# Own layers with both halves of the activations in one 512-column matmul, and a ring of eight weight slots

## What was changed

The high and low activations move into one buffer, in which each batch's 256 high and 256 low columns lie side by side. In the own layers one 512-column matmul multiplies the high weights by both halves, into a whole PSUM bank per unit: high by high lands in its first half, high by low in its second. A 256-column matmul adds low by high to the first half. VectorE then adds both halves to the residual in two instructions per tile, where it had two in layer 0 and one in layer 2. Raw weights get eight slots; the masks are merged in place in them, so the merge buffer is gone, and of a pair's 16 merges 11 stand in VectorE's program in the shared layer 1 (before: 8) and 5 in layer 2 (before: 8). GpSimd reloads the residual from the input for the next pair, where layer 0 before added high and low activations. The staging of the next pair's input moves to the low-rank buffer.

```diff
-        act_hi = [sb(f"act_hi{s}", [P, KT * N], F32R) for s in range(2)]
-        act_lo = [sb(f"act_lo{s}", [P, KT * N], F32R) for s in range(2)]
+        act = [sb(f"act{s}", [P, KT * 2 * N], F32R) for s in range(2)]
...
-        raw = sb("raw", [P, RING * UNIT], F32)
+        raw = sb("raw", [P, RAW * UNIT], F32)
...
-        merged = sb("merged", [P, RING * UNIT], F32)
-
-        stage = merged
...
+        stage = lora_b_raw
...
+            def own_products(s, ks, k_wait=None):
+                j, b = s // PAIR, s % PAIR
+                both = banks[s]
+                main = both[:, 0:TOKENS]
                 for k in ks:
...
-                    nc.tensor.matmul(out_ap, hi, x_hi, start=(k == 0), stop=False)
-                    nc.tensor.matmul(out_ap, hi, x_lo, start=False, stop=False)
-                    last = nc.tensor.matmul(out_ap, lo, x_hi, start=False, stop=(close and k == KT - 1))
+                    hi, lo = weights(s, k)
+                    x = (k * PAIR + b) * 2 * TOKENS
+                    nc.tensor.matmul(both, hi, act[0][:, x:x + 2 * TOKENS], start=(k == 0), stop=False)
+                    last = nc.tensor.matmul(main, lo, act[0][:, x:x + TOKENS], start=False, stop=(k == KT - 1))
...
+            def sum_main(p, layer, o, first=False):
+                own_tile_done(p, layer, o)
+                r = by_batch(tile(resid, o))
                 if layer == 0:
...
+                    nc.vector.tensor_tensor(r, own_sum(o % OWN_BANKS, 0), r, ALU.add).then_inc(main_summed, 1)
                 else:
                     nc.vector.scalar_tensor_tensor(
...
+                        r, own_sum(o % OWN_BANKS, 0), bias[:, (layer - 1) * OT + o:(layer - 1) * OT + o + 1],
+                        r, ALU.add, ALU.add).then_inc(main_summed, 1)
+
+            def sum_cross(p, layer, o):
+
+                dve.wait_ge(main_summed, PHASE_TILES * p + layer // 2 * OT + o + 1)
+                r = by_batch(tile(resid, o))
+                nc.vector.tensor_tensor(r, own_sum(o % OWN_BANKS, 1), r, ALU.add).then_inc(tile_drained, 1)
...
+            def layer2(p):
+                base = PHASE_UNITS + OWN_UNITS
+                for n in range(OT - 2):
+                    merged_lo(p, RING + 2 * n)
+                    sum_main(p, 2, n)
+                    merged_lo(p, RING + 2 * n + 1)
+                    sum_cross(p, 2, n)
+                    result_lo(p, 2, n)
+                    if n < 5:
+                        merge(p, 11 + n)
```

More of the change, by code:

```diff
@@ L43 @@
 UNIT = KT * P
+RAW = 8
 RING = 4
@@ L135, in tile, with by_batch, halves, act_hi @@
             return buf[:, bass.ds(o * N, N)]
-        def slot(buf, s):
+        def by_batch(ap):
+            return ap.rearrange("p (b n) -> p b n", b=PAIR)
+        def halves(s, o):
+            return act[s][:, o * 2 * N:(o + 1) * 2 * N].rearrange("p (b h n) -> p b h n", b=PAIR, h=2)
+        def act_hi(s, o):
+            return halves(s, o)[:, :, 0, :]
+        def act_lo(s, o):
+            return halves(s, o)[:, :, 1, :]
+        def own_sum(j, half):
+            return own_banks[j][:, :].rearrange("p (b h n) -> p b h n", b=PAIR, h=2)[:, :, half, :]
+        def raw_slot(buf, u):
+            s = u % RAW
+            return buf[:, s * UNIT:(s + 1) * UNIT]
+        def slot(buf, u):
+            s = u % RING
             return buf[:, s * UNIT:(s + 1) * UNIT]
@@ L150, in _, with load_unit @@
         def _(sp):
-            def after_split(p, u):
+            def load_unit(p, u, j, buf, src):
                 sp.wait_ge(w_ready, PAIR_UNITS * p + u + 1)
[L155 to L162, removed]
+                sp.dma_start(raw_slot(buf, j), src).then_inc(raw_loaded[j % RAW], 16)
             def pick(table, i):
@@ L169, in load_lora @@
                 sp.wait_ge(lora_ready, 2 * p + half + 1)
+                if half == 0:
+                    sp.wait_ge(act_ready, PAIR_TILES * p + KT)
                 for b in range(PAIR):
@@ L223, in _, with next_residual @@
         def _(pool):
-            pool.sem_inc(results_stored, 1)
+            def next_residual(p, o):
+                pool.wait_ge(stored[o], 16 * (p + 1))
+                pool.dma_start(tile(resid, o), x[bass.ds((p + 1) * KT + o, 1), :, :].rearrange(
+                    "a p n -> (a p) n")).then_inc(resid_loaded[o], 16)
             pool.dma_start(coeff_sb[:, :], coeff).then_inc(consts_loaded, 16)
@@ L228, in _ @@
             for o in range(OT):
-                pool.wait_ge(w_ready, OWN_UNITS + o + 1)
-                pool.dma_start(slot(w2_sb, o), w2[o, :, :]).then_inc(w2_loaded, 16)
+                pool.wait_ge(w_ready, RAW + RING + o + 1)
+                pool.dma_start(w2_sb[:, o * UNIT:(o + 1) * UNIT], w2[o, :, :]).then_inc(w2_loaded, 16)
             with pool.Fori(0, PAIRS - 1) as p:
-                with pool.Fori(0, OT) as o:
+                for o in range(OT):
                     pool.wait_ge(tile_drained, PAIR_TILES * p + o + DRAINED0 + 3 * OT + 1)
@@ L236, in _ @@
                     pool.dma_start(out[bass.ds(p * OT + o, 1), :, :].rearrange("a p n -> (a p) n"),
-                                   tile(resid, o)).then_inc(stored, 16)
-                pool.wait_ge(stored, 16 * OT * p + 16 * OT)
-                pool.sem_inc(results_stored, 1)
-        @block.scalar
[L243 to L253, removed]
+                                   tile(resid, o)).then_inc(stored[o], 16)
@@ new lines, in _, with wait_loaded, weight_hi, sign @@
+                    if o >= 2:
+                        next_residual(p, o - 2)
+                for o in range(OT - 2, OT):
+                    next_residual(p, o)
+        @block.scalar
+        def _(act_e):
+            def wait_loaded(p, u):
+                act_e.wait_ge(raw_loaded[u % RAW], 16 * (PAIR_GROUPS * p + u // RAW + 1))
+            def weight_hi(p, u):
+                wait_loaded(p, u)
+                act_e.wait_ge(units_done, PAIR_UNITS * p + u + 1)
+                nc.scalar.activation(slot(w_hi, u), raw_slot(raw, u), ACT.Copy).then_inc(w_hi_ready, 1)
+            def sign(p, m):
+                wait_loaded(p, PHASE_UNITS + m)
+                nc.scalar.activation(raw_slot(raw, m), raw_slot(raw_mask, m), ACT.Copy,
@@ L254, in sign, with merged_hi @@
                                      scale=2.0, bias=-1.0).then_inc(sign_ready, 1)
[L256 to L260, removed]
+            def merged_hi(p, m):
+                act_e.wait_ge(merged_ready, OWN_UNITS * p + m + 1)
+                act_e.wait_ge(units_done, PAIR_UNITS * p + PHASE_UNITS + m + 1)
+                nc.scalar.activation(slot(w_hi, m), raw_slot(raw, m), ACT.Copy).then_inc(w_hi_ready, 1)
@@ L262, in result_hi @@
             def result_hi(p, layer, o):
-                act.wait_ge(tile_drained, PAIR_TILES * p + layer * OT + o + DRAINED0 + 1)
-                nc.scalar.activation(tile(act_hi[(layer + 1) % 2], o), tile(resid, o),
+                act_e.wait_ge(tile_drained, PAIR_TILES * p + layer * OT + o + DRAINED0 + 1)
+                nc.scalar.activation(act_hi((layer + 1) % 2, o), by_batch(tile(resid, o)),
                                      ACT.Copy).then_inc(act_hi_ready, 1)
             def first_hi(k):
-                act.wait_ge(first_loaded[k], 16)
@@ L278, in lora_hi @@
+                nc.scalar.activation(act_hi(0, k), by_batch(tile(stage, k % STAGE)), ACT.Copy).then_inc(
+                    act_hi_ready, 1)
             def lora_hi(p, half, scale):
-                act.wait_ge(lora_loaded, 16 * PAIR * (1 + 2 * STACK) * (2 * p + half + 1))
+                act_e.wait_ge(lora_loaded, 16 * PAIR * (1 + 2 * STACK) * (2 * p + half + 1))
                 for b in range(PAIR):
@@ L283, in lora_hi @@
                                          ACT.Copy, scale=scale).then_inc(lora_hi_ready, 1)
[L285 to L319, removed]
+            def h_hi(p, half):
+                act_e.wait_ge(h_summed, 2 * p + half + 1)
+                nc.scalar.activation(lora_h[:, :], banks[LORA_BANK], ACT.Copy).then_inc(h_hi_ready, 1)
+            def layer0(p):
+                for n in range(OT - 2):
+                    weight_hi(p, RING + 2 * n)
+                    weight_hi(p, RING + 2 * n + 1)
+                    result_hi(p, 0, n)
+                for n in range(OT - 2, OT):
+                    weight_hi(p, RING + 2 * n)
+                    result_hi(p, 0, n)
+                    weight_hi(p, RING + 2 * n + 1)
@@ new lines, in layer1 @@
+            def layer1(p):
+                base = OWN_UNITS
+                lora_hi(p, 0, LORA_SCALE[1])
+                sign(p, 0)
+                sign(p, 1)
+                weight_hi(p, base + 4)
+                sign(p, 2)
+                sign(p, 3)
+                weight_hi(p, base + 5)
+                sign(p, 4)
+                weight_hi(p, base + 6)
+                h_hi(p, 0)
+                sign(p, 5)
+                weight_hi(p, base + 7)
+                sign(p, 6)
+                for o in range(RING):
```

(236 more changed lines are left out.)

157 lines of the change are left out of this document (58 added, 99 removed).

## The computation

```python
# x: (8, 256, 1024)
x = x + einsum('bsi,boi->bso', x, W0[ids0])                              # layer 0: a weight per batch
x = x + einsum('bti,oi->bto', x, W1) + b1 + lora(x, A1[ids1], B1[ids1]) * 2   # layer 1: shared weight
x = x + einsum('bsi,oi->bso', x, W2) + b2 \
      + einsum('bsi,bio->bso', x, 2 * mask - 1) * coeff[:, None, None]   # layer 2: a mask per batch
x = x + einsum('bsd,od->bso', x, W3) + b3 + lora(x, A3[ids3], B3[ids3])  # layer 3: shared weight
```

## The kernel as it stood

| | before |
|---|---|
| timed runs, median of 3 | 787.01 us (785.88 to 787.50) |
| span of the profiled execution, first to last instruction | 784.1 us |
| TensorE matmul busy | 766.3 us (98%), 4992 matmuls |
| TensorE weight load busy | 704.6 us (90%) |
| VectorE busy | 536.2 us (68%) |
| ScalarE busy | 362.6 us (46%) |
| granted TensorE clock, mean | 0.999 |
| DMA | 131.24 MB, mean 167 GB/s |
| chain that ended last, by engine | PE 94%, DMA 2%, SyncE's queue 1%, DVE 1% |

### One profiled run, no edit

The page is one execution under the profiler, slowest core; times in us unless marked ns, Lnnn a source line. Parts: engine busy times, 40 slices in busy tenths (PEclk is TensorE's granted clock), DMA queues, the critical chain, the costliest instruction groups (busy, mean ns, idle before and its releaser), DMA issues.

```text
span 784.1 us, 14165 instructions
## 1 busy us (share of the span) xinstructions
PE 766.3 (98%) x4992; PEld 704.6 (90%) x4992; DVE 536.2 (68%) x593; ACT 362.6 (46%) x426; POOL 19.7 (3%) x40
## 2 busy tenths in 40 slices
PE   2999999999999999999999999999999999999998
PEld 2998889988999889998899988999889998899886
DVE  5767779854586687975457667897456775799631
ACT  5435457541354455743234445664324444576410
POOL 1011000001000000000100000000010000000000
PEclk9999999999999999999999999999999999999999
DMA  7688534543666443553556634464275563445311
GB/s 256 226 223 324 178 115 160 168 161 106 242 189 219 138 156 107 168 186 121 198 188 188 222 108 160 134 209 149 63 273 168 168 214 99 169 144 184 107 54 54
DMA packets 43028, 131.24 MB, mean 167 GB/s; under 512 B 6664, under 2 KB 8712, under 8 KB 43016
## 3 DMA queue, kind: packets, MB, share of 16 engines
q1 hardware_dynamic: 38664, 118.51, 45.8%
q0 software_dynamic: 3200, 10.50, 3.9%
q10 hardware_dynamic: 1152, 2.10, 0.8%
HBM read 122.70 MB, written 8.39 MB: 167 GB/s over the span
## 4 chain that ended last, share of the span: by engine, by line
PE 94%; DMA 2%; SPq 1%; DVE 1%; issue 1%; ACT 0%; DVEq 0%; ACTq 0%
PE bank L556 29%; PE bank L557 29%; PE bank L558 29%; PE bank L606 4%; DMA raw<-w_dram 2%; PE bank L616 2%; SPq L174 1%; DVE w_lo L377 0%; DMA pair_ids<-ids_dram 0%; ACT w_hi L249 0%; SPq L184 0%; SPq L162 0%; DVE resid L405 0%; DVE resid L408 0%; SPq L171 0%
## 5 line engine op out<-in xcount | busy, mean ns | idle before, releaser
L556 PE MATMUL bank<-act_hi,w_hi 128*128 128x256 f32 (+1 forms) x1536 | 490.7, 319 | 14.6 <-DVE w_lo L377 14.4
L557 PE MATMUL bank<-act_lo,w_hi 128*128 128x256 f32 (+1 forms) x1536 | 490.3, 319 | 0.0
L558 PE MATMUL bank<-act_hi,w_lo 128*128 128x256 f32 (+1 forms) x1536 | 489.7, 319 | 0.0
L556 PEld LDWEIGHTS bank<-act_hi,w_hi 128*128 128x128 f32 x1536 | 293.6, 191 | 33.8 <-DVE w_lo L377 14.4
L558 PEld LDWEIGHTS bank<-act_hi,w_lo 128*128 128x128 f32 x1536 | 293.6, 191 | 20.3
L557 PEld LDWEIGHTS bank<-act_lo,w_hi 128*128 128x128 f32 x1536 | 293.8, 191 | 18.1
L377 DVE TENSOR_TENSOR w_lo<-raw,w_hi 128x1024 fp32r<-128x1024 f32 x128 | 156.0, 1223 | 132.8 <-ACT w_hi L249 132.0
L249 ACT ACTIVATE w_hi<-raw 128x1024 fp32r<-128x1024 f32 x128 | 134.5, 1056 | 221.4 <-PE bank L558 195.3
L265 ACT ACTIVATE act_hi<-resid 128x512 fp32r<-128x512 f32 (+1 forms) x96 | 60.7, 632 | 135.5 <-DVE resid L411 96.1
L411 DVE SCALAR_TENSOR_TENSOR resid<-bank,bias,resid 128x512 f32<-128x512 f32 (+1 forms) x96 | 70.4, 748 | 56.0 <-PE bank L616 48.5
L377 DVE TENSOR_TENSOR act_lo<-resid,act_hi 128x512 fp32r<-128x512 f32 (+1 forms) x104 | 71.1, 686 | 17.7 <-ACT act_hi L265 11.2
(11 more groups left out here) (21 smaller groups left out, 159.3 us busy)
## 6 DMA issues: line engine op xcount, KB each, us to landing
raw<-w_dram SPq DMA_DIRECT2D x128, 512.0 KB, 4.0
raw<-mask_dram SPq DMA_DIRECT2D x64, 512.0 KB, 3.4
lora_b_raw<-lb_dram SPq DMA_DIRECT2D x128, 64.0 KB, 2.2
merged<-x_dram SPq DMA_DIRECT2D x24, 256.0 KB, 3.2
out_dram<-resid POOLq DMA_DIRECT2D x24, 256.0 KB, 2.4
w_sb<-w_dram POOLq DMA_DIRECT2D x8, 512.0 KB, 6.0
resid<-x_dram ACTq DMA_DIRECT2D x8, 256.0 KB, 5.9
out_dram<-resid SPq DMA_DIRECT2D x8, 256.0 KB, 2.1
```

The lines of the kernel that those rows point to most:

```text
L556: nc.tensor.matmul(out_ap, hi, x_hi, start=(k == 0), stop=False)
L557: nc.tensor.matmul(out_ap, hi, x_lo, start=False, stop=False)
L558: last = nc.tensor.matmul(out_ap, lo, x_hi, start=False, stop=(close and k == KT - 1))
```

## On the chip

The kernel needs nearly the same time, 0.5% more.

| | before | after |
|---|---|---|
| timed runs, median | 786.69 us (4 runs, 785.88 to 787.50) | 790.75 us (4 runs, 789.97 to 791.71) |
| ratio to before | | 1.005, 95% interval 1.0035 to 1.0064 |
| profiled execution: its own time, its span | span 784.1 us | 789.97 us, span 788.4 us |
| matmuls | 4992 | 3968 |
| chain that ended last, by engine | PE 94%, DVE 1% | PE 80%, DVE 10%, issue 5%, ACT 3% |

The account below looks back on a forecast made before the run. The prediction took TensorE's matmul stream to bound the kernel almost alone: 787.0 us, less 13.5 for the shorter stream, plus 1 for gain lost in the first group, gives 774.5 us, range 771.5 to 783 us.

Parts of the forecast that it names:

- VectorE's work in layer 2: Layer 2: VectorE goes from 41.05 of 46 us busy to about 42.7 of 44.3; tight, but weights and masks come ahead.
- The rival named: Masked tiles: VectorE, awaiting ScalarE's high half between additions, frees banks late; 6.9 not 5.55 us, kernel near 800; slower 0.07.
- the gain of the matmul stream: Own layers: 1024 triples of narrow matmuls, 0.360 us, become wide plus narrow, 0.347 us; stream about 13.5 us shorter.
- the shared layers: Shared layers keep their matmuls; three merges of 1.28 us per pair move into the one before layer 2, which has room.
- two additions per tile: Layer 0, VectorE: two additions replace two, so no addition is added there.
- the 1 us set aside for the start: First group, where splitting sets the pace: 1 us allowed for lost gain.

## Review

### Why the prediction was wrong

The forecast was 774.5 us and a gain; the kernel takes 790.75 us, slower than the 786.69 us of before.

**Main cause: the order of VectorE's and ScalarE's programs in layer 2.** In a tile with a merge (a mask scaled and added to W2) the change puts the second of the two additions behind a split of the next weights. The result's high half (ScalarE), its low half (VectorE), the next sign (ScalarE) and the merge (VectorE) then follow one another across two engines, and VectorE waits 0.70 us for the high half and 0.26 us for the sign per tile. It completes a tile in 6.46 us where TensorE needs 5.65 us, TensorE waits for PSUM banks, and layer 2 takes 48.4 us where it took 46.08 us before. With nothing but the second addition moved ahead of that split, the waits in these tiles went, layer 2 fell to 45.23 us in all four pairs of batches, and the kernel to 778.57 us: 12.2 us for one line, beside a kernel before that measured 786.13 us then. In "Perfetto Trace Analysis", section "Optimization Strategy", the Trainium skill reads the same gap repeating on the engine that should be saturated as a possible lack of SBUF or PSUM for the next tile. Here TensorE's gaps were on PSUM banks, and they went with the same banks and buffers, by order alone.

**The step that failed:** the prediction added up VectorE's work in layer 2, 42.7 of 44.3 us, called it tight, and let it pass because weight slots are refilled ahead and masks prefetched. The work itself was put a little high: with the addition moved, VectorE is busy 41.25 of 45.23 us and TensorE waits for it nowhere in layer 2. But a sum of busy times does not hold the waits of an engine that takes its instructions in order, and the prefetch is on another path: what TensorE waited for was a bank, not a weight. The Trainium skill, in "TensorE: Matmul & The Clock Gate", section "Architectural detail: the array is 16× 32×32, not 1× 128×128", says that ScalarE's and VectorE's queues are strictly first in, first out. The runs agree: with the merge put ahead of the result's low half, VectorE stood still for 1.65 us until the sign was there, though the high half that the low half needs had been ready for 1 us. The same instructions took 790.75 us as changed, 778.57 us with the second addition first, 783.81 us with ScalarE's sign ahead of the high half, and 803.98 us, in one run, with the merge ahead of the low half.

The order stood in the diff and could have been walked through. In the kernel before, a merge and a split stood between the addition (L411) and the low half of its result (the last line), long enough for ScalarE's 0.63 us, and VectorE's timeline shows no wait there:

```profile
322.71 0.75 DVE L411 SCALAR_TENSOR_TENSOR resid<-bank,bias,resid 128x512 f32 x1
323.37 1.28 DVE L388 SCALAR_TENSOR_TENSOR merged<-raw,coeff_sb,w_sb 128x1024 f32<-128x1024 f32 x1
324.56 1.22 DVE L377 TENSOR_TENSOR w_lo<-merged,w_hi 128x1024 fp32r<-128x1024 f32 x1
325.70 0.69 DVE L377 TENSOR_TENSOR act_lo<-resid,act_hi  x1
```

**The rival named was close, and off in its place.** It had VectorE waiting for ScalarE's high half between the two additions, where the split of a weight stands, 6.9 us per tile and 800 us in all. The wait was for the high half of the result, behind the second addition, and the tile took 6.46 us. The prediction gave it a chance of 0.07 and did not add up one tile with a merge: by durations that is 5.84 us, above the 5.55 us that it gave TensorE, and so a reason to look closer. Run back to back, those instructions took 5.46 us, so it was not the work that broke the tile.

**A term mis-sized: the gain of the matmul stream.** That three narrow matmuls (256 columns) cost more than a wide (512) and a narrow one was right. The two paces were taken from stretches of like matmuls, 0.120 and 0.227 us, and added to 0.347 us. Alternating, the matmuls reached that pace in the first layer 0, which gained 1.6 us of the 1.7 forecast, and in the last three quarters of the third; in most other stretches a pair took 0.353 us, and a layer gained 0.85 us. With the second addition moved, the eight own layers gained 7.0 us together, and not 13.5, which is why that kernel stands 7.6 us under the one before, and not 12. Two wide matmuls and then their two narrow ones took 0.348 us per pair in one run. Why the alternation has two paces stays open.

**Right:** the shared layers kept their 49.4 us, layer 0 has room for two additions per tile (TensorE waited there once for a bank, 0.38 us), and the 1 us set aside for the start, where the first weights are being split, was not needed.

### What to carry to other kernels

When a change adds an instruction to an engine that has room, walk its program in order through one period: what hands a result to another engine should come early, and what takes the answer back late, with work in between that is at least as long as the round trip. A repeating gap on the bounding engine is not yet a lack of buffers or of throughput; look at whether the engine that it waits for stands still itself. And a pace added up from runs of equal instructions still has to be checked on the mixed run: here some stretches kept it and most were 2% slower.

### What the runs showed of the hardware

Each matmul with its own weight load cost about 0.013 us beyond its columns: 0.120 us for 256 columns, 0.227 us for 512, at a granted clock of 1.00, which is 2.4 GHz. In the Trainium skill, "TensorE: Matmul & The Clock Gate", section "Back-to-back issue gap", the fixed part of an isolated matmul is 2.5 ns, and spacing under a stream of weight loads is set by both operations; the trace of these float32 matmuls shows the larger figure, and it decides here.

Alternating 512- and 256-column matmuls has two paces in one execution, both at a granted clock of 1.00: 0.353 us per pair over the whole second layer 0, and 0.347 us, the two paces added, in the first. In the third the pace changed from the one to the other at a wait of TensorE for a bank, and it did so in the kernel with the second addition moved as well (32 pairs at 0.353 us, then 95 at 0.347 us). Not every wait does it: behind 8 of the 16 waits in layer 2 the next tile ran at 0.347 us or just under, behind the others at 0.352 to 0.354 us. Two wide and then two narrow matmuls took 0.348 us per pair throughout layer 0. What sets the pace was not taken apart.
